# Softmax attention issued tile by tile inside the edge stage, linear attention with centred weights

### Which function is being tuned?

```python
# layer 0, linear attention, 4 heads of 64, over all 2500 nodes
q, k, v = heads(xn @ wq.T), heads(xn @ wk.T), heads(xn @ wv.T)
k, v = layer_norm(k, g_k, b_k), layer_norm(v, g_v, b_v)      # per head
out0 = (q @ (k^T v / 2500)) @ wo.T + bo
...
# layer 1
xn = layernorm(x)
hid = relu((xn[src] + edge_attr) @ W1 + b1)                  # 40000 x 256
x1 = xn + segment_sum(hid @ W2 + b2, dst)
q, k, v = split(xn @ Wqkv)                                   # 8 heads of 32
q = softmax(q, axis=features of a head) * 32 ** -0.5
k = softmax(k, axis=nodes)
x = x + x1 + layernorm_gamma((q @ (k^T v)) @ Wout)
x = x + one_of_8_experts(layernorm(x))
```

### What does the change do?

Attention of layer 1 loses its stage. A class `Attention` cuts it into 77 steps `u`, two to a set of the edge stage. Steps 0 to 9 make the keys of two tiles each, 10 to 12 find the peak, from 11 on every second step takes one tile of queries and values through softmax, transposition and the key-value product, 52 and 53 scale and cut out the heads, 54 to 63 make two tiles of outputs each, 65 measures and 66 to 75 join two tiles each to `x`. TensorE does step 2s after the second pair of set s and step 2s + 1 at the set's end; VectorE and ScalarE do half a step after each pair. `x + xn` moves from GpSimd to VectorE, the sum of exponentials becomes a 129th column of ones in the value block. In PSUM the edge stage goes from 4 to 3 projection banks and from 2 banks to 1 each for lanes and tiles; `hidden` from 3 sets to 2; the attributes are loaded a pair (256 KB) at a time into a ring of eight.

What is left after the edges is `node_messages`: edge sums transposed, copied, times W2, added, statistics. The third layer norm and the product with W1 become one block, `normalise_to_first`; its table is stored in five parts and its statistics are taken in the mixture's last loop; W1 and b1 are loaded in the mixture, attention's weights behind the last store.

In linear attention the key and value weights are loaded and centred per head in `neighbour_sums`, so the projections come out centred. ScalarE squares and copies them out of PSUM (four banks); GpSimd's gain and shift go, and enter once, in the 128 x 128 head blocks, with the help of a column of ones and of sums of keys. `lanes.vector_steps` keeps its place behind VectorE's last scaling, and VectorE's new joining steps stand behind it.

```diff
-ATTR_RING = 3
+ATTR_RING = 8
+PAIRS, SET_PAIRS = -(-BLOCKS // 2), SET_BLOCKS // 2
...
+                sp.dma_start(w_kv[:, :, 0:DIM], A["wk_T"].rearrange("(k p) n -> p k n", p=128)).then_inc(kv_loaded, 16)
+                sp.dma_start(w_kv[:, :, DIM:], A["wv_T"].rearrange("(k p) n -> p k n", p=128)).then_inc(kv_loaded, 16)
...
+                dve.wait_ge(kv_loaded, 32)
+                by_head = lambda a: a.rearrange("p k (h d) -> p k h d", d=HEAD0)
+                chain.tick(nc.vector.tensor_reduce(w_mean[:], by_head(w_kv[:]), AX.X, ALU.add))
+                chain.wait(dve)
+                for k in range(KB):
+                    nc.vector.scalar_tensor_tensor(by_head(w_kv[:])[:, k], w_mean[:, k, :].unsqueeze(2).broadcast_to([128, 2 * HEADS0, HEAD0]),
+                                                   -1.0 / HEAD0, by_head(w_kv[:])[:, k], ALU.mult, ALU.add)
...
+                for t in range(2 * GROUP):
+                    project(t)
+                pe.wait_ge(filled, 1)
+                for t in range(2 * GROUP, TILES):
+                    project(t)
+                    correlate(t - 2 * GROUP)
+                for t in range(TILES - 2 * GROUP, TILES):
+                    correlate(t)
+                pe.wait_ge(added, GROUPS)
+                for g in range(GROUPS):
+                    last = nc.tensor.matmul(product[:, 0, 0:DIM], c.ones[:P, :], k_sum[:, g, :], start=(g == 0), stop=(g == GROUPS - 1))
+                last.then_inc(row_ready, 1)
...
+                def add_keys(g):
+
+                    dve.wait_ge(scaled, (g + 1) * GROUP)
+                    nc.vector.tensor_reduce(k_sum[:, g, :], kv[:, g * GROUP:(g + 1) * GROUP, 1:1 + DIM].rearrange("p t d -> p d t"),
+                                            AX.X, ALU.add).then_inc(added, 1)
...
+                    if g >= 1:
+                        add_keys(g - 1)
+                add_keys(GROUPS - 1)
                 lanes.vector_steps(dve)
+                dve.wait_ge(loaded, 8 * 16)
+                dve.wait_ge(row_ready, 1)
...
-                pool.wait_ge(loaded, 6 * 16)
-                for t in range(TILES):
-                    tile = row(kv, t).rearrange("p (n h d) -> p n h d", n=2, d=HEAD0)
-                    pool.wait_ge(scaled, t + 1)
-                    nc.gpsimd.tensor_tensor(tile, tile, gain[:].unsqueeze(2).broadcast_to([P, 2, HEADS0, HEAD0]),
-                                            ALU.mult).then_inc(gained, 1)
-                    pool.wait_ge(gained, t + 1)
-                    nc.gpsimd.tensor_tensor(tile, tile, shift[:].unsqueeze(2).broadcast_to([P, 2, HEADS0, HEAD0]),
-                                            ALU.add).then_inc(shifted, 1)
...
+                    nc.scalar.activation(square[:, t % 2, :], projected[:, t % BANKS, :], ACT.Square).then_inc(squared, 1)
+                    nc.scalar.activation(by_side(t), projected[:, t % BANKS, :].rearrange("p (n d) -> p n d", n=2), ACT.Copy).then_inc(kept, 1)
...
+    s, j = k // SET_PAIRS, k % SET_PAIRS
+    source = A["edge_attr_sets"][s][:, j * 2 * DIM:(j + 1) * 2 * DIM] if s < SETS - 1 else A["edge_attr_tail"]
+    sp.dma_start(attr[:, k % ATTR_RING, 0:2 * DIM if s < SETS - 1 else DIM], source).then_inc(attr_loaded[k % ATTR_RING], 16)
...
+def normalise_to_first(p, c, A, x, xn, xn_T, w, b, attr, attr_loaded, table, others):
...
+                for k in range(ATTR_RING):
+                    load_attributes(sp, A, attr, attr_loaded, k)
+                for q in range(PARTS):
+                    sp.wait_ge(kept, (q + 1) * SIZE)
+                    load_rows(sp, table[q * SIZE * P:(q + 1) * SIZE * P, :].rearrange("(t p) d -> p t d", p=P),
+                              rows[:, q * SIZE:(q + 1) * SIZE, :], stored)
+                others.sync(sp)
+                sp.wait_ge(stored, 32 * PARTS)
...
+                for t in range(TILES):
+                    nc.vector.tensor_scalar(xn[:, t, 0:DIM], x[:, t, :], mean[:, t:t + 1], std[:, t:t + 1],
+                                            ALU.subtract, ALU.mult).then_inc(normed, 1)
+                    if t >= 5:
+                        add_bias(t - 5)
...
+                    if t >= 2:
+                        project(t - 2)
...
+class Attention:
+
+
+    KEYS, PEAK, PAIRS_AT, SCALE = TILES // 2, TILES // 2, TILES // 2 + 1, 3 * TILES - 8
+    OUTS = SCALE + 2
+    NORM = OUTS + TILES // 2 + 1
+    JOIN = NORM + 1
...
+        if u < self.KEYS:
+            for t in (2 * u, 2 * u + 1):
+                if t >= 3:
+                    pe.wait_ge(self.k_kept, t - 2)
+                for b in range(KB):
+                    last = nc.tensor.matmul(bank[:P, t % 3, 0:DIM], xn_T[:, b, tile_of(t)], w.qkv[:, b, DIM:2 * DIM],
+                                            start=(b == 0), stop=(b == KB - 1))
+                last.then_inc(self.k_ready, 1)
...
+        n, second = divmod(u - self.PAIRS_AT, 2)
+        if 1 <= n <= TILES and not second:
+            t = n - 1
+            pe.wait_ge(self.q_ready, t + 1)
+            if t == 0:
+                pe.wait_ge(self.peak_kept, 1)
+            else:
+                pe.wait_ge(self.q_kept, t)
+            for b in range(KB):
+                last = nc.tensor.transpose(bank[:, 1, b * P:(b + 1) * P], self.q[:, b * 128:(b + 1) * 128], self.ident[:P, :P])
+            last.then_inc(self.q_turned, 1)
+            pe.wait_ge(self.k_exped, t + 1)
+            pe.wait_ge(self.v_kept, t + 1)
+            for b in range(KB):
+                last = nc.tensor.matmul(bank[:, 2, b * DIM:b * DIM + 129], self.xn[:, t, b * 128:(b + 1) * 128], self.v[:, t % 2, b, :],
+                                        start=False, stop=(t == TILES - 1), skip_group_check=True)
+            last.then_inc(self.correlated, 1)
+        if 0 <= n < TILES and not second:
+            if n >= 1:
+                pe.wait_ge(self.v_kept, n)
+                pe.wait_ge(self.q_less, n)
+            for part in range(2):
+                for b in range(KB):
+                    last = nc.tensor.matmul(bank[:P, 0, part * DIM:(part + 1) * DIM], xn_T[:, b, tile_of(n)],
+                                            w.qkv[:, b, 2 * part * DIM:(2 * part + 1) * DIM], start=(b == 0), stop=(b == KB - 1))
+            last.then_inc(self.qv_ready, 1)
...
+            if not late and h == 0:
+                dve.wait_ge(self.qv_ready, t + 1)
+                if t >= 1:
+                    dve.wait_ge(self.q_turned, t)
+                nc.vector.tensor_reduce(self.q_peak[:], heads, AX.X, ALU.max).then_inc(self.q_peaked, 1)
+                dve.wait_ge(self.q_peaked, t + 1)
+                nc.vector.tensor_tensor(mine, heads, spread(self.q_peak), ALU.subtract).then_inc(self.q_less, 1)
+            if not late and h == 1:
+                dve.wait_ge(self.peak_kept, 1)
+                nc.vector.tensor_tensor(xn[:, t, 0:DIM], xn[:, t, 0:DIM], self.peak[:], ALU.subtract).then_inc(self.k_less, 1)
+            if late and h == 0:
+                dve.wait_ge(self.q_exped, t + 1)
+                chain.tick(nc.vector.tensor_reduce(self.q_sum[:], mine, AX.X, ALU.add))
+                chain.wait(dve)
+                chain.tick(nc.vector.reciprocal(self.q_sum[:], self.q_sum[:]))
+                chain.wait(dve)
+                nc.vector.tensor_tensor(mine, mine, spread(self.q_sum), ALU.mult).then_inc(self.q_ready, 1)
...
-    GATHERED, HIDDEN_RING, BANKS = 12, 3, 4
-    PAIRS = -(-BLOCKS // 2)
-    SET_PAIRS = SET_BLOCKS // 2
+    GATHERED, HIDDEN_RING, BANKS = 12, 2, 3
...
+                    for k in pairs_of(s):
+                        project(k)
+                        if k % SET_PAIRS == 1:
+                            attention.tensor(pe, 2 * s)
...
+                    if s < SETS - 1:
+                        attention.tensor(pe, 2 * s + 1)
...
+                        if s < SETS - 1:
+                            attention.vector(dve, k // 2, k % 2)
...
+                            attention.scalar(act, k // 2, k % 2)
+                        if s >= 1 and k == pairs_of(s)[0] + 3:
+                            keep_lanes(s - 1)
...
+def node_messages(p, c, x, hidden_sum, w):
...
+                turn(0)
+                turn(1)
+                for t in range(TILES):
+                    pe.wait_ge(sum_copied, t + 1)
+                    if t >= 4:
+                        pe.wait_ge(added, t - 3)
+                    for b in range(KB):
+                        last = nc.tensor.matmul(outs[:, t % 4, 0:DIM], sum_T[:, t % 2, b * P:(b + 1) * P], w.second[:, b, :],
+                                                start=(b == 0), stop=(b == KB - 1))
+                    last.then_inc(message_ready, 1)
+                    if t + 2 < TILES:
+                        turn(t + 2)
...
+                for t in range(TILES):
+                    dve.wait_ge(message_ready, t + 1)
+                    nc.vector.tensor_tensor(x[:, t, :], outs[:, t % 4, 0:DIM], x[:, t, :], ALU.add).then_inc(added, 1)
+                    if t >= 1:
```

(47 more changed lines are left out.)

772 lines of the change are left out of this document (382 added, 390 removed).

### What did one profiled run look like?

One profiled execution on the slowest core, in us unless ns is written; L12 is line 12 of the kernel. 1 busy time (PEld: TensorE's weight loads), 2 busy tenths in 40 slices (PEclk: granted clock), 3 DMA queues, 4 the chain that ended last, 5 costly groups with the idle time before them and its releaser, 6 DMA issues. The chain is left out here.

```text
span 1630.2 us, 22784 instructions
## 1 busy us (share of the span) xinstructions
PE 1298.3 (80%) x7494; PEld 933.0 (57%) x7494; DVE 862.5 (53%) x2528; ACT 440.7 (27%) x874; POOL 592.7 (36%) x725
## 2 busy tenths in 40 slices
PE   0899999975487289925689998998959596993997
PEld 0556666942346167714567676776735473553886
DVE  4599999138857744455233333333338794224332
ACT  0355555001022123301122222232224313322110
POOL 0011110006730357710477777777740300001442
PEclk9999999987688589967899999999979798996999
DMA  3000000040000623362566666666410005549551
GB/s 81 7 2 1 2 2 2 2 102 4 3 10 1 218 73 99 97 137 88 173 207 207 209 208 207 208 206 208 159 56 0 1 1 166 156 104 236 165 184 63
DMA packets 79847, 165.28 MB, mean 101 GB/s; under 512 B 12973, under 2 KB 56909, under 8 KB 74353
## 3 DMA queue, kind: packets, MB, share of 16 engines
q1 hardware_dynamic: 55009, 91.16, 18.6%
q0 software_dynamic: 24720, 72.61, 14.4%
HBM read 138.11 MB, written 27.63 MB: 102 GB/s over the span
## 5 line engine op out<-in xcount | busy, mean ns | idle before, releaser
L1713 POOL DMA_INDIRECT em_gathered<-edge_table,el_which x313 | 300.0, 958 | 95.5 <-issue 74.5
L1727 PE MATMUL em_projected<-em_w,em_attr 128*128 128x256 f32 x1252 | 294.0, 390 | 43.9 <-DVE em_hidden L1798 31.1
L1727 PEld LDWEIGHTS em_projected<-em_w,em_attr 128*128 128x128 f32 x1252 | 237.6, 193 | 97.8 <-DVE em_hidden L1798 44.8
L1798 DVE TENSOR_TENSOR em_hidden<-em_projected,em_gathered 128x512 f32<-128x512 f32 (+1 forms) x157 | 107.2, 688 | 262.5 <-DMA em_gathered<-edge_table,el_which 243.7
L1818 ACT ACTIVATE em_hidden<-em_hidden 128x512 f32<-128x512 f32 (+1 forms) x157 | 98.5, 628 | 322.0 <-DVE em_hidden L1798 319.3
L387 DVE TENSOR_SCALAR nm_hot_key<-nm_key_order,nm_key_now 125x500 bf16<-125x500 int16 x500 | 175.0, 350 | 0.0
L430 PE MATMUL nm_acc<-nm_hot_key,nm_hot_a 125*125 125x500 bf16 x500 | 161.4, 399 | 0.3
L386 DVE TENSOR_SCALAR nm_hot_a<-nm_order,nm_key_now 125x125 bf16<-125x125 int16 x500 | 129.1, 258 | 0.0
L430 PEld LDWEIGHTS nm_acc<-nm_hot_key,nm_hot_a 125*125 125x125 bf16 x500 | 61.4, 134 | 77.9 <-DVE nm_hot_key L387 68.9
L2405 PE MATMUL oe_banks<-oe_wd,xn_T 128*128 x432 | 98.4, 382 | 0.0
L374 POOL TENSOR_TENSOR nm_key_now<-ek_keys,ek_window_base 125x10 f32<-125x10 f32 x100 | 25.1, 251 | 197.7 <-DVE nm_hot_key L387 194.3
(11 more groups left out here) (434 smaller groups left out, 2389.3 us busy)
## 6 DMA issues: line engine op xcount, KB each, us to landing
em_attr<-in_edge_attr_sets SPq DMA_DIRECT2D x39, 1024.0 KB
oe_table<-state SPq DMA_DIRECT2D x20, 448.0 KB
oe_wd<-in_ffn_Wd SPq DMA_DIRECT2D x8, 1024.0 KB, 12.3
em_gathered<-edge_table,el_which POOLq DMA_INDIRECT x313, 2.8
state<-in_x SPq DMA_DIRECT2D x2, 2240.0 KB
mx_w<-in_ffn_w SPq DMA_DIRECT2D x16, 256.0 KB
oe_table<-state SPq DMA_DIRECT2D x1, 2248.8 KB
mx_xn_rows<-state SPq DMA_DIRECT2D x1, 2240.0 KB
```

Of the source, the lines that this page charges most:

```text
L1713: nc.gpsimd.indirect_dma_start(out=gathered[:, n % GATHERED, :], out_offset=None, in_=table, in_offset=bass.IndirectOffsetOnAxis(ap=lanes. ...
L1727: last = nc.tensor.matmul(projected[:, k % BANKS, n % 2, :], blocks[:, n % SET_BLOCKS, f, :], w1[:, f, :], start=(f == 0), stop=(f == KB - 1))
L1798: nc.vector.tensor_tensor(pair_slots(k), projected[:, k % BANKS, 0:width, :], gathered[:, at:at + width, :], ALU.add).then_inc(pre_ready, 1)
```

### How long did it take before?

| | us |
|---|---|
| median of 3 runs (lowest, highest) | 1631.31 (1630.41, 1631.79) |
| the profiled execution | 1632.27 |
| its span, first to last instruction | 1630.2 |
| TensorE busy in the span | 1298.3 (80%) |
| VectorE, GpSimd, ScalarE busy | 862.5, 592.7, 440.7 |
| mean granted TensorE clock | 0.908 |

### Did it help?

The edit saved 7.8% of the run time.

The changed kernel takes 1504.05 us (median of 8 runs, 1502.48 to 1507.41) against 1630.92 for the kernel before on the same chip (8 runs, 1628.51 to 1632.5): a ratio of 0.9225, 95% interval 0.9215 to 0.9235, 126.9 us less. 1526 was predicted, with 1498 to 1568 as range.

The account below looks back on a forecast made before the run. Gathers paced the edge stage; with attention added TensorE would. Edge stage +53, softmax stage -122.5, linear attention -25, norm and first product -13 sum to -107.5 from 1632.3, 1524.8; forecast 1526 us, own range 1505 to 1545, with rivals 1498 to 1568.

Parts of the forecast that it names:

- The two terms of TensorE's sum, 87 and 348 us: Edge stage, TensorE: 87 us of added attention work and 348 us of the stage's own work, together 435.
- semaphore waits in some 60 steps at 0.2, 12: Edge stage: waits between engines for attention's steps, 0.2 us in each of some 60 steps, 12 us.
- Gathers that run out near the end, 2: Edge stage: gathers run out near its end, adding 2 us around TensorE's 435.
- gathers beside VectorE, 11.6 us a set: Edge stage: new VectorE work lengthens gathers by 0.2 us each, so GpSimd needs 11.6 us per key or joining set.
- Linear attention, -25: Linear attention stage ends at 429 to 431 us against 455.8, 25 us less; bounds -45 and -5.
- Node messages, 28: What remains of the softmax attention stage takes 28 us of 150.5, TensorE its bound: -122.5 us.
- Norm and first product, -13 net: Third layer norm with first edge product: 34 us for 51.7, -17.7; mixture's tail +5; net -13.
- Handshakes (+50): Rival, edge stage: VectorE's set-wise work delays attention, TensorE idles 1 to 1.5 us in 40 steps more; 1576 us, chance 0.15.
- gathers as the bound (+20): Rival, edge stage: VectorE instructions on SBUF block gathers for their full 0.42 us, 456 us of gathers; 1546 us, chance 0.10.
- Linear attention did not keep its length: Rival, linear attention: its small VectorE steps take as long as GpSimd's passes did, +25 us; 1551 us, chance 0.10.
- attention did not fit into TensorE's slack: Rival, edge stage: attention fits in TensorE's slack and the stage stays unchanged; 1473 us, chance 0.02.
- The clock (+178): Rival, edge stage: waits lower TensorE's granted clock to 0.71, +178 us; 1704 us, decided by mean clock under 0.80, chance 0.03.

Follow-up runs that it names:

- padded kernel: Changed kernel with eight VectorE additions of 125x256 ahead of each query tile's normalisation in the edge stage: 1553.0 us (ratio 0.9526).
- GpSimd's spare passes: Changed kernel with two GpSimd passes of 125x512 on a buffer of its own after each scaled tile of linear attention: 1510.85 us (ratio 0.9299).

### Why was the prediction right, and where not?

The measured 1504.05 us lies in the range of 1498 to 1568, but 1 us below the forecast's own 1505 to 1545, and the prediction names nothing that would take the time from 1505 to 1498. The bounds moved as it said; one term of the edge stage's sum was far too large.

- **Gathers paced the edge stage; TensorE would.** Shown from both sides by halving the gathers. The two terms of TensorE's sum, 87 and 348 us, measured 86.6 and 354.0, in busy time and by a difference of kernels.
- **The step that failed is "semaphore waits in some 60 steps at 0.2, 12".** TensorE's waits for attention's steps came to 2.1 us, 1.9 of them the one-off round trips (peak 1.7, block scaling 0.2), which the prediction had priced apart at 3; the handshakes themselves came to 0.2. The prediction had worked out 2.74 us of cover for a chain of 2.1 and then still priced each step. The padded kernel puts this slack at 0.9 us, 0.3 from the prediction's 0.6. The terms around the stream's 435 us add up to 30.8; what came instead is 5.6 us by which TensorE's busy time is above 435 and 9.0 in which it is not busy, 14.6. Term by term, cold start with all of the stream's own error 5.6 for 4, handshakes 0.2 for 12, round trips 1.9 for 3, gathers that run out 0 for 2, waits among the last sums and copies 1.7 for 5, last copy to next stage 5.2 for 4.8. The stage of 449.6 us is thus below the 460 to 475 that the prediction named; its own bound for waits of nothing was +35, and +36.8 came.
- **Gathers that run out near the end, 2; gathers beside VectorE, 11.6 us a set.** Neither came. The mean gather rose from 958 ns to 983, 7.5 us over 313, in an engine that now has time. The one row of 1.15 us was among the long ones (median 946 ns, longest 1377) and was priced as if every VectorE instruction made one; in the padded kernel an addition costs 0.03 us.
- **Linear attention, -25**: -26.5. Its near hit is partly luck: three errors cancelled. Key sums took 2.3 to 2.4 us each for 1.4, +2.9. The prediction's terms up to EdgeLanes add to 401.7, not to the 402.6 that it wrote, so the sum already held 0.9 of that. EdgeLanes took 13.3 for 15.2, -1.9: its small steps got shorter without GpSimd beside them (the cast `el_up` 0.17 us for 1.24; beside GpSimd's spare passes it took 1.05), while the wait in it grew from 4.9 to 7.0, since the round trip from the store on kept its 7.7 to 8.0 us. What the prediction did not see is that this wait was movable.
- **Node messages, 28**: 25.4, TensorE busy 23.64 of it. Allowances for cold start and ends were 2.6 too many; which of them is not worked out.
- **Norm and first product, -13 net**: -14, by 28.7 and 32.5 for 28.5 and 34.
- **Rivals.** Handshakes (+50) and gathers as the bound (+20) would need TensorE to wait; it does not. Linear attention did not keep its length (85.7 for 112.2), and attention did not fit into TensorE's slack (+36.8). The clock (+178) needed less than 0.80; it is 0.99. The padded kernel shows the first and the last in small: stops of 0.8 to 2.8 us cost a further 9.3 us by the clock. The first rival's mechanism is thus real; in sets without tile sums it starts 0.9 us of VectorE work further on.

The three smaller misses all had the same sign as the large one. For the handshakes the cover had been counted and was not used; for the smaller ones this is not shown.

### What carries over to other kernels?

When work moves into the slack of a stage, add up the instruction stream of the engine that will be full; if the other engines' chains fit into the slack between question and answer, take their handshakes at zero, and test the slack by padding. Here 12 us of handshakes came to 0.2. To know which engine bounds a stage, halve the other one's work: 52.8 us in one kernel and 0.2 in the other settle it. When a step leaves the path, look at where its DMA round trip stands in its queue before moving it: the same move lost some 5 us behind a 2.5 MB load; ahead of it, and with the key sums' gain of some 4, it brought 11.6.

### What did the runs show of the hardware?

- With TensorE busy almost without a break, the granted clock was 1.00 in the middle of the changed kernel's edge stage. With stops of 0.84 and 2.76 us in turn it fell behind five of the ten longer stops (0.59 in 889.6 to 893.6 us) and behind none of the shorter; TensorE's busy time in the stage was 9.3 us longer.
- GpSimd's and VectorE's elementwise passes on separate buffers slow each other: VectorE's 125x512 from 684 to 1523 ns, GpSimd's from 1042 to up to 1422. VectorE's reduction of one operand beside them kept its 2.40 us.
- Gathers issued beside VectorE's 125x256 additions took 1.02 us on average for 0.95 without, and over the stage the mean was the same (979 and 983 ns) with 68 us more of additions.
- The small store and spreading back through DRAM took 16.6 us (353.3 to 369.9) behind a load of 2.5 MB on the same queue, and 8.0 (405.8 to 413.8) with nothing ahead, in the changed kernel.
